# Mixture-of-experts layer: three of 23 tiles added up by token on PE instead of scattered through HBM

**Profile.** The page is one execution under the profiler, slowest core; times in us unless marked ns, Lnnn a source line. Parts: engine busy times, 40 slices in busy tenths (PEclk is TensorE's granted clock), DMA queues, the critical chain, the costliest instruction groups (busy, mean ns, idle before and its releaser), DMA issues.

```text
span 112.3 us, 2288 instructions
## 1 busy us (share of the span) xinstructions
PE 87.8 (78%) x744; PEld 83.1 (74%) x744; DVE 50.3 (45%) x160; ACT 40.9 (36%) x119; POOL 57.0 (51%) x72
## 2 busy tenths in 40 slices
PE   0459999857998789999999999999999999700000
PEld 0448997536997579999999999999999999600000
DVE  5759699779952133333333333333333333600291
ACT  3287803199752033333333333333333333100260
POOL 7459900640007777777777777777533333340000
PEclk9999999999999999999999999999999999995555
DMA  2984999616054447678886998877766100003613
GB/s 64 264 343 88 356 385 420 254 16 197 0 187 126 159 149 274 197 159 242 282 279 127 194 347 237 277 255 220 242 197 222 42 24 16 0 0 118 255 73 114
DMA packets 7172, 20.78 MB, mean 185 GB/s; under 512 B 1542, under 2 KB 1930, under 8 KB 7033
## 3 DMA queue, kind: packets, MB, share of 16 engines
q1 hardware_dynamic: 5161, 17.41, 45.8%
q0 software_dynamic: 1440, 2.50, 10.3%
q10 hardware_dynamic: 560, 0.73, 1.9%
HBM read 18.53 MB, written 2.56 MB: 188 GB/s over the span
## 4 chain that ended last, share of the span: by engine, by line
PE 68%; DVE 13%; DMA 9%; issue 4%; ACT 2%; POOL 1%; POOLq 0%; ACTq 0%; DVEq 0%
PE ps_g L838 18%; PE ps_u L845 18%; PE ps_out L859 16%; DMA y_back<-y_d 4%; DMA tok<-tok_d,get_at 3%; PE ps_out L825 2%; DMA y_d<-y_sb,put_at 2%; PE ps_x L784 2%; PE ps_x L712 2%; PE ps_g L745 2%; PE ps_x L768 2%; PE ps_x L821 2%; DVE o_sb L705 1%; DVE pick_slot L606 1%; PE ps_u L726 1%
## 5 line engine op out<-in xcount | busy, mean ns | idle before, releaser
L376 POOL DMA_INDIRECT y_d<-y_sb,put_at x23 | 22.6, 984 | 17.1 <-ACT y_sb L456 13.4
L370 POOL DMA_INDIRECT tok<-tok_d,get_at x21 | 20.9, 995 | 15.7 <-DVE get_at L663 9.6
L838 PE MATMUL ps_g<-tok_t,w_ring 128*128 128x128 f32 x184 | 24.7, 277 | 1.2 <-DVE tok_t L592 1.2
L859 PE MATMUL ps_out<-wd_all,hid_t 128*128 (+1 forms) x184 | 24.5, 276 | 1.0 <-ACT y_sb L456 1.0
L592 DVE COPY tok_t<-ps_out 128x128 f32<-128x128 f32 x21 | 6.1, 292 | 40.7 <-PE ps_out L825 40.7
L845 PE MATMUL ps_u<-tok_t,w_ring 128*128 128x128 f32 x184 | 24.3, 275 | 0.0
L838 PEld LDWEIGHTS ps_g<-tok_t,w_ring 128*128 128x128 f32 x184 | 22.4, 192 | 1.9 <-DVE tok_t L592 1.8
L859 PEld LDWEIGHTS ps_out<-wd_all,hid_t 128*128 128x128 f32 x184 | 22.4, 192 | 1.4 <-issue 0.7
L845 PEld LDWEIGHTS ps_u<-tok_t,w_ring 128*128 128x128 f32 x184 | 22.4, 192 | 0.0
L436 ACT ACTIVATE relu_g<-ps_g 128x512 f32<-128x512 f32 x23 | 13.7, 597 | 19.1 <-PE ps_g L838 19.1
L671 DVE TENSOR_TENSOR hid_t<-relu_g,ps_u 128x512 f32<-128x512 f32 x23 | 15.6, 678 | 3.0 <-PE ps_u L845 3.0
(11 more groups left out here) (130 smaller groups left out, 93.6 us busy)
## 6 DMA issues: line engine op xcount, KB each, us to landing
w_ring<-w_gate_up SPq DMA_DIRECT2D x23, 512.0 KB, 3.8
wd_all<-w_down SPq DMA_DIRECT2D x1, 2048.0 KB, 7.7
ctx_sb<-ctx_rows SPq DMA_DIRECT2D x2, 512.0 KB, 5.0
x_sb<-x_rows SPq DMA_DIRECT2D x2, 256.0 KB, 5.8
tok_d<-xr SPq DMA_DIRECT2D x2, 256.0 KB, 3.3
y_back<-y_d SPq DMA_DIRECT2D x1, 512.0 KB, 4.6
y_back<-y_d ACTq DMA_DIRECT2D x1, 512.0 KB, 5.0
out<-o_sb SPq DMA_DIRECT2D x2, 256.0 KB, 2.0
```

The source lines that it names most:

```text
L370: nc.gpsimd.indirect_dma_start(out=tok[:, j, :], out_offset=None, in_=tok_d, in_offset=bass.IndirectOffsetOnAxis(ap=get_at[:, j:j + 1], ax ...
L376: nc.gpsimd.indirect_dma_start(out=y_d, out_offset=bass.IndirectOffsetOnAxis(ap=put_at[:, j:j + 1], axis=0), in_=y_sb[:, j, :], in_offset= ...
L838: last = nc.tensor.matmul(ps_g[j % 2][:, c * P:(c + 1) * P], w_ring[:, j % RING, c * P:(c + 1) * P], tok_t[:, j % 3, :], start=True, stop= ...
L859: last = nc.tensor.matmul(ps_out[1][:, 0:D], hid_t[:, j % 2, c * P:(c + 1) * P], wd[:, c * D:(c + 1) * D], start=(c == 0), stop=(c == FC - 1))
```

**Timings so far.**

| quantity | value |
|---|---|
| time, median of 3 runs | 115.69 us (115.37 to 115.75) |
| the profiled execution's own time | 113.98 us |
| its span in the trace | 112.3 us |
| PE busy | 87.8 us (78% of the span) |
| DVE busy | 50.3 us (45%) |
| ACT busy | 40.9 us (36%) |
| POOL busy | 57.0 us (51%) |
| granted TensorE clock, mean | 0.951 |
| DMA traffic | 20.78 MB, 185 GB/s |

**Task.**

```python
def ffn(x1):                                   # x = x1 + ffn(layernorm(x1))
    xt = layernorm(x1).reshape(T, D)
    scores = softmax(xt @ Wr.T)                # [T, 8]
    k_scores, k_ids = top_k(scores, 2)
    k_w = k_scores / (k_scores.sum(-1) + eps)
    combine = sum(one_hot(k_ids, E) * k_w[..., None], axis=1)
    g = einsum('td,efd->etf', xt, Wg)
    u = einsum('td,efd->etf', xt, Wu)
    out_e = einsum('etf,edf->etd', relu(g) * u, Wd)
    return einsum('te,etd->td', combine, out_e)
```

**Modification.** Tiles 20 to 22 are no longer scattered. DVE multiplies, for each token and choice, the choice's weight with the one-hot of its tile, in three bf16 parts that add up to the float32 value. PE gathers these by slot with sixteen matmuls against `in_row`, and DVE sums the parts to `slot_weight`. ACT scales the late tiles' rows with it where it copies them. DVE makes a one-hot `slot_token` (slot by token) for each late tile; PE multiplies it with the scaled rows and sums over the three tiles in the two banks of `ps_x`. DVE adds these sums at the end. Since the places of the late slots in `y_d` are not written any more, `y_d` is first filled with zeros by four DMAs on the queue of SP. Both read-backs are now issued by SP, and four buffers share memory with older ones.

```diff
--- before.py
+++ after.py
@@ -33,6 +33,9 @@
 NT = (TOP * T + E * (P - 1)) // P
 
 DIRECT = 2
+
+LATE = 3
+PARTS = 3
 MORE = T // P - 1
 RING = 4
 LN_EPS = 1e-5
@@ -69,7 +72,6 @@
         x_sb = sb("x_sb", [P, B, D])
         x_t = sb("x_t", [P, B * S])
         ctx_sb = sb("ctx_sb", [P, B, CW])
-        ctx_sq = sb("ctx_sq", [PL, B, CW])
         patch = sb("patch", [PL + 1, B, D])
         ctx_ss = sb("ctx_ss", [PL, B])
         ctx_ms = sb("ctx_ms", [PL, B])
@@ -161,9 +163,22 @@
         hid_t = sb("hid_t", [P, 2, F])
         y_sb = sb("y_sb", [P, NT, D])
         y_back = sb("y_back", [P, TOP, B, D])
-        y_first = sb("y_first", [P, B, D])
-        y_second = sb("y_second", [P, B, D])
-        o_sb = sb("o_sb", [P, B, D])
+
+        ctx_sq = y_back[:].rearrange("p k b d -> p (k b d)")
+        y_first = x_h
+        y_second = xr
+        o_sb = x_sb
+        zeros = sb("zeros", [P, 512])
+        token_i = sb("token_i", [P, B, S], I32)
+        token_id = sb("token_id", [P, B * S])
+        no_slot = sb("no_slot", [P, LATE])
+        late_id = sb("late_id", [P, LATE])
+        slot_token = sb("slot_token", [P, LATE, B * S])
+        late_weight = sb("late_weight", [P, KB, LATE])
+        rest1 = sb("rest1", [P, KB, LATE])
+        rest2 = sb("rest2", [P, KB, LATE])
+        weight_part = sb("weight_part", [P, KB, PARTS, LATE], BF16)
+        slot_weight = sb("slot_weight", [P, LATE])
 
         desc = con[:, C_DESC:C_DESC + E].rearrange("p (a e) -> p a e", a=1).to_broadcast([P, B, E])
 
@@ -243,6 +258,14 @@
         hid_done = sem("hid_done")
         y_done = sem("y_done")
         y_ready = sem("y_ready")
+        token_ready = sem("token_ready")
+        zero_ready = sem("zero_ready")
+        y_zeroed = sem("y_zeroed")
+        part_ready = sem("part_ready")
+        slot_weight_ps = sem("slot_weight_ps")
+        slot_weight_ready = sem("slot_weight_ready")
+        slot_token_ready = sem("slot_token_ready")
+        late_ps = sem("late_ps")
         second_ready = sem("second_ready")
         out_ready = sem("out_ready")
 
@@ -280,6 +303,11 @@
             for j in range(RING, E):
                 sp.wait_ge(u_done, j - RING + 1)
                 sp.dma_start(w_ring[:, j % RING, :], w_gate_up[j, :, :]).then_inc(ring_in[j % RING], 16)
+
+            sp.wait_ge(zero_ready, 1)
+            zv = y_d.rearrange("(c p r) d -> c p (r d)", c=4, p=P)
+            for c in range(4):
+                sp.dma_start(zv[c, :, :], zeros[:]).then_inc(y_zeroed, 16)
             sp.wait_ge(expert_ready, 1)
             for j in range(E, NT):
                 e = sp.value_load(expert_of[j:j + 1, 0:1], min_val=0, max_val=E - 1)
@@ -288,9 +316,10 @@
                              ).then_inc(ring_in[j % RING], 16)
 
             yv = y_d.rearrange("(k s b) d -> k s b d", k=TOP, b=B)
-            sp.wait_ge(put_done, 16 * NT)
-            sp.dma_start(y_back[:, :, seqs(0), :].rearrange("p k b d -> p k (b d)"),
-                         yv[:, :, seqs(0), :].rearrange("k s b d -> s k (b d)")).then_inc(y_in[0], 16)
+            sp.wait_ge(put_done, 16 * (NT - LATE))
+            for h in range(HALVES):
+                sp.dma_start(y_back[:, :, seqs(h), :].rearrange("p k b d -> p k (b d)"),
+                             yv[:, :, seqs(h), :].rearrange("k s b d -> s k (b d)")).then_inc(y_in[h], 16)
             ov = out.rearrange("s (b d) -> s b d", b=B)
             for h in range(HALVES):
                 sp.wait_ge(out_ready, h + 1)
@@ -357,6 +386,8 @@
             pool.wait_ge(rstd_ready, HALVES + 1)
             nc.gpsimd.tensor_tensor(shift[:], mean_n[:], rstd[:, 1, :], ALU.mult).then_inc(shift_ready, 1)
 
+            nc.gpsimd.iota(token_i[:], pattern=[[1, B], [B, S]], base=0, channel_multiplier=0).then_inc(token_ready, 1)
+
 
             nc.gpsimd.indirect_dma_start(
                 out=tok[:, 0, :], out_offset=None, in_=x_rows.rearrange("s (b d) -> (s b) d", b=B),
@@ -371,7 +402,8 @@
                     out=tok[:, j, :], out_offset=None, in_=tok_d,
                     in_offset=bass.IndirectOffsetOnAxis(ap=get_at[:, j:j + 1], axis=0),
                     bounds_check=T - 1, oob_is_err=False).then_inc(tok_in[j], 16)
-            for j in range(NT):
+            pool.wait_ge(y_zeroed, 64)
+            for j in range(NT - LATE):
                 pool.wait_ge(y_ready, j + 1)
                 nc.gpsimd.indirect_dma_start(
                     out=y_d, out_offset=bass.IndirectOffsetOnAxis(ap=put_at[:, j:j + 1], axis=0),
@@ -387,7 +419,7 @@
 
                 act.wait_ge(ctx_half[h], 16)
                 for b in range(h * HB, (h + 1) * HB):
-                    nc.scalar.activation(ctx_sq[:, b, :], ctx_sb[0:PL, b, :], ACT.Square, accum_out=ctx_ss[:, b:b + 1]
+                    nc.scalar.activation(ctx_sq[0:PL, b * CW:(b + 1) * CW], ctx_sb[0:PL, b, :], ACT.Square, accum_out=ctx_ss[:, b:b + 1]
                                          ).then_inc(ss_ready, 1)
 
             act.wait_ge(winc_ps, 1)
@@ -453,17 +485,19 @@
             def copy_y(j):
 
                 act.wait_ge(y_done, j + 1)
-                nc.scalar.activation(y_sb[:, j, :], ps_out[1][:, 0:D], ACT.Copy).then_inc(y_ready, 1)
+                if j < NT - LATE:
+                    nc.scalar.activation(y_sb[:, j, :], ps_out[1][:, 0:D], ACT.Copy).then_inc(y_ready, 1)
+                else:
+                    at = j - (NT - LATE)
+                    act.wait_ge(slot_weight_ready, 1)
+                    nc.scalar.activation(y_sb[:, j, :], ps_out[1][:, 0:D], ACT.Copy, scale=slot_weight[:, at:at + 1]
+                                         ).then_inc(y_ready, 1)
 
             for j in range(NT):
                 if j + 1 < NT:
                     relu(j + 1)
                 copy_y(j)
 
-            yv = y_d.rearrange("(k s b) d -> k s b d", k=TOP, b=B)
-            act.wait_ge(put_done, 16 * NT)
-            act.dma_start(y_back[:, :, seqs(1), :].rearrange("p k b d -> p k (b d)"),
-                          yv[:, :, seqs(1), :].rearrange("k s b d -> s k (b d)")).then_inc(y_in[1], 16)
             act.wait_ge(weight_ready, 1)
             for h in range(HALVES):
                 act.wait_ge(y_in[h], 16)
@@ -505,6 +539,7 @@
             nc.vector.memset(seq_cols[:], 0.0).then_inc(zeros_ready, 1)
             nc.vector.memset(seq_rows[:], 0.0).then_inc(zeros_ready, 1)
             nc.vector.memset(mix[96:P, :, :], 1.0).then_inc(zeros_ready, 1)
+            nc.vector.memset(zeros[:], 0.0).then_inc(zero_ready, 1)
             dve.wait_ge(iota_ready, 1)
             nc.vector.tensor_copy(t1[:], t1_i[:])
             step(nc.vector.tensor_copy(p1[:], p1_i[:]))
@@ -682,6 +717,41 @@
                 chain(nc.vector.reciprocal(weight[:, 0, :], den[:]))
                 nc.vector.tensor_tensor(weight[:, 1, :], ex2[:], weight[:, 0, :], ALU.mult).then_inc(weight_ready, 1)
 
+            def split_weights():
+
+
+                late = slice(NT - LATE, NT)
+                dve.wait_ge(weight_ready, 1)
+                chain(nc.vector.tensor_tensor(
+                    late_weight[:], in_tile[:, :, late],
+                    weight[:].rearrange("p k (b a) -> p (k b) a", a=1).to_broadcast([P, KB, LATE]), ALU.mult))
+                chain(nc.vector.tensor_copy(weight_part[:, :, 0, :], late_weight[:]))
+                chain(nc.vector.tensor_tensor(rest1[:], late_weight[:], weight_part[:, :, 0, :], ALU.subtract))
+                chain(nc.vector.tensor_copy(weight_part[:, :, 1, :], rest1[:]))
+                chain(nc.vector.tensor_tensor(rest2[:], rest1[:], weight_part[:, :, 1, :], ALU.subtract))
+                nc.vector.tensor_copy(weight_part[:, :, 2, :], rest2[:]).then_inc(part_ready, 1)
+
+            def late_slots():
+
+
+                late = slice(NT - LATE, NT)
+                dve.wait_ge(token_ready, 1)
+                at = step(nc.vector.tensor_copy(token_id[:], token_i[:].rearrange("p b s -> p (b s)")))
+                chain(nc.vector.tensor_scalar(no_slot[:], put_at[:, late], float(TOP * T), float(T), ALU.is_ge, ALU.mult))
+                chain(nc.vector.tensor_tensor(late_id[:], no_slot[:], get_at[:, late], ALU.add))
+                dve.wait_ge(dve_step, at)
+
+            def match_tokens(at):
+
+                nc.vector.tensor_scalar(slot_token[:, at, :], token_id[:], late_id[:, at:at + 1], None, ALU.is_equal
+                                        ).then_inc(slot_token_ready, 1)
+
+            def sum_parts():
+
+                dve.wait_ge(slot_weight_ps, 1)
+                nc.vector.reduce_sum(slot_weight[:], ps_x[0][:, 0:PARTS * LATE].rearrange("p (c j) -> p j c", c=PARTS),
+                                     AX_X).then_inc(slot_weight_ready, 1)
+
             hidden(0)
             for e in range(2, DIRECT):
                 match_rank(e)
@@ -692,18 +762,32 @@
                     copy_tokt(j + 2)
                 if j + 2 != DIRECT and j + 1 < NT:
                     hidden(j + 1)
-            weigh_choices()
-
```

(53 more changed lines are left out.)

**Estimate beforehand.** The prediction took PE, then a serial tail of scatter, read-backs, scaling, adding and storing, to bound the kernel. DVE ending at 104.9 against 109.81 gave 4.9 less, 0.3 was given back: 111.1 us, range 110.0 to 112.8.

**Effect.** Faster: a run takes 4.9% less time than it did.

The change makes the kernel faster: 109.06 us (108.42 to 110.01, 4 executions) against 115.53 us for the kernel before, a ratio of 0.9506 with a 95% interval of 0.9451 to 0.9561. That is 6.5 us between these medians. The ratio leaves out executions more than 1.5 per cent above the fastest one of the same kernel, and by it the gain is 5.7 us (5.1 to 6.3 by the interval). The range that was forecast began at 110.0, so the change gave more than the prediction allowed. Of the kernel after it is the other way round: the profiled one, at 110.01, is the longest of its four.

What follows compares the result with a forecast made beforehand.

Steps and rivals of the forecast that it cites:

- What the scatter of tile 19 frees: Kernel's tail: tile 19's scatter lands near 94.1, 7.2 earlier; read-back starts near 95.0 and lands by 100.2.
- What PE's end costs: PE after tile 21's end at 97.3: 1.8 per late tile and down 0.9, ending at 103.6.
- What sets the end now: End: DVE scales the read-back to 102.1 with ACT beside it, then four adds, ending at 104.9 against 109.81.
- The 0.3 us given back for stores close together: End of the kernel: 0.3, an estimate, given back for the two stores now close together.
- What the front costs: Ahead of the last tiles: zeros memset 0.45 and slot-weight matmuls 0.41, moving PE's end of tile 21 by 0.9.
- The zeros memset of DVE: First chain, on DVE: half as wide as the mix memset of 0.91, so 0.45 added.
- The zeros in the weight queue: Weight queue: the zeros, 1 MB, are two weight loads' worth, which the ring of four should just absorb.
- The way to end slower that the prediction named: Tile loop and read-back: PE starved by over 6 us, read-backs serial (4.6 more), about 117.5; slower given 0.04.
- The sum (4.6 us less): Whole kernel: DVE ends 4.9 earlier, less 0.3 given back for the stores; forecast time 111.1 us.

Runs made afterwards that it cites:

- the second comparison: The kernel after, unchanged, timed again against the kernel before on the same chip: 108.9 us (108.63 to 108.96), ratio 0.9488 (0.941 to 0.9566).

**Why the prediction was right in its mechanism and wrong in its size.**

The main cause of the gain is that the read-back of the scattered tiles no longer waits for the last tile. In the kernel before, the last tile's copy, its scatter (2.13 us) and the read-back (4.58) ran one after another with PE idle. In the kernel after, the read-back is issued at 95.98, 5.2 us before the last tile's rows are ready, and lands beneath PE's remaining work. With everything of the change kept but the read-back made to wait for the last tile, the kernel took 113.86 us instead of 108.9 to 109.1. By the ratios to the kernel before (0.990 against 0.951 and 0.949) some 4.5 to 4.8 of about 5.7 us are this overlap.

Below, the front is what lies ahead of the moment at which PE has finished the up product of the last tile, tile 22 (95.46 in the trace before, 97.24 in the trace after), and the end is what lies behind it.

- **What the scatter of tile 19 frees: right.** The prediction had the read-back start 1.4 us ahead of that moment and land 5.2 after its start, of which its row gives 4.58 and the rest is not worked out. It started 1.3 ahead, and its second half had landed 4.9 after its start. The read-backs on one queue did not run one after the other: the halves landed 3.3 and 4.4 us from their issue, against 4.6 and 5.0 on two queues before. The Trainium skill, "Trainium Kernel Development and Optimization", section "Key Constraints", says that DMAs from the queues of SP, ACT and POOL run on the same 16 DMA engines, and that issuing from several saves only issue time. These traces agree: all was in 4.9 us after the first issue on one queue, and 5.0 on two.
- **What PE's end costs: the duration was right.** The prediction had PE finish 7.2 us after the same moment, and it took 7.15 (each late tile 1.79 us). It does not bind, if only by half a microsecond (PE ends at 104.39, DVE's last add begins at 104.9): with the one-hot matmuls of tiles 21 and 22 left out the kernel took 109.38 us, no less than the 108.9 with them, and the end was as long (10.95 us).
- **What sets the end now: right in the sum, incomplete in the reason.** The prediction took DVE's scaling and its four adds. The chain has ACT instead: ACT works in order, so it copies tile 22 (100.85) before it scales a half that had landed at 99.3, and its 2.44 us of scaling are on the chain, with DVE's last adds of 0.70 and 0.69 behind them. For the end as a whole, 11.3 us were forecast, and 11.0 and 10.9 measured, against 16.8 before. The 0.3 us given back for stores close together were mis-sized: from DVE's last add to the end of the span it is 2.6 us now and was 2.5.
- **What the front costs: too high.** The sixteen matmuls that gather the weights took 0.39 us, as forecast (0.41). The zeros memset of DVE (0.48) was booked with 0.45 and cost nothing: DVE's conversion of the mask, which comes behind it, ended at 3.65 us in the trace after and at 3.71 in the trace before. With all the added work kept and the old end put back, the kernel took 115.50 us against 114.86, so 0.6 in all (0.5 by the ratio), against 0.9 forecast. The zeros in the weight queue starved nothing: PE is busy for 52.00 of the 52 us from 45 to 97, although the median weight load lands after 4.8 us instead of 3.8. The way to end slower that the prediction named (PE starved by 6 us, the read-backs one after the other for 4.6 more) did not come about in either part, and its 117.5 is not the sum of these parts, which on top of 111.1 is 121.7.
- **What failed: two terms of the sum, and the base that it was taken from.** The memset was priced at 0.45 us and cost nothing, and the stores were priced at 0.3 and cost 0.1. The sum (4.6 us less) was read from an execution of 113.98 us and taken off a median of 115.69; taken off 113.98 it gives 109.4, and 109.06 was measured. Executions of the kernel before run from 113.57 to 115.8 us, and the range was too narrow for that. The end is 16.7 to 16.8 us in every trace with the old end, short or long, so the difference lies in the front: in the one trace of a long execution with the old end (115.47 us, with the change's added work in it) the front was 1.5 us longer than in the trace that the sum was read from, and only 0.4 of this was the new matmuls. Most of the rest is sixteen matmuls of the first stage, at 12 to 15 us, which took 2.80 us instead of 1.85 at the lower level of TensorE's clock.

In numbers: 4.6 forecast, 0.45 for the memset that cost nothing and 0.3 for the stores and the end make 5.4 us. The measured difference of medians is 6.5 us in the first four executions of each kernel and 6.2 in the second comparison, with intervals of ratio from 0.9451 to 0.9561 and from 0.941 to 0.9566. Of 5.4 us alone the ratio would be 0.953, which lies in both.

The mean granted clock of single executions tells where the remaining 0.8 to 1.1 us come from. Of 48 executions of the kernel before, 19 have 0.950 to 0.955 and a median of 114.28 us, and 29 have 0.927 to 0.943 and a median of 115.1. Of the kernel after, seven of eight have 0.992 to 1.0 and a median of 108.89, and the eighth has 0.981 and took 110.01. Its trace has a stretch of lower clock in the front (22.2 to 25.6 us), and so has the trace of the long execution above (clock 0.939); the traces of the kernel before with 0.951 and 0.954, and that of the kernel after with 0.995, have none. Between the executions of the higher clock the difference is 114.28 - 108.89 = 5.4 us, what the corrected sum gives. So most of the rest goes with the share of executions in the lower group, 29 of 48 before against 1 of 8 after. The changed front as such does not keep such a stretch away: in four variants of the changed kernel that share it (old end, delayed read-back, one late tile, two late tiles' matmuls left out) 19 of 34 executions are in the lower group. Why the kernel after had it only once in eight isn't settled by these runs, chance included.

**What to carry to other kernels.**

Where a kernel ends in a chain of a scatter to memory, a read-back and a reduction, let the last few tiles take another way into the sum, one that stays on the chip, and size their number so that scatter and read-back land while the last tiles are computed. One late tile brought 1.0 us here and three brought nearly 6, although each cost PE 1.8 us, since PE had been idle in that time. Three is also about the limit in this kernel: PE now ends half a microsecond before it would bind, and a fourth would cost it another 1.8 (an estimate from these rows; not run). Before taking a sum off a median, set the profiled execution's own time beside it: here they were 1.7 us apart, of a miss of 2.0.

**What the runs showed that was not expected.**

The same sixteen float32 matmuls of the first stage took 1.85 us in the profiled execution of before, 2.80 with the old end and the added work, 2.94 in the first trace of after, and 2.29 in its second. In the first trace of after their median was 421 ns and that of their weight loads 333, against 275 and 192 before. Rows of that trace (ns, lowest, median and highest; us, first and last start):

```profile
L829 PEld LDWEIGHTS ps_g<-w_in_c,x_t x16: 192/333/337, 12.6 to 15.6; 128*128 128x128 f32 x16
L829 PE MATMUL ps_g<-w_in_c,x_t x16: 274/421/421, 12.8 to 15.7; 128*128 128x128 f32 x16
```

Matmuls of the same shape stand on one other line at two times of that trace:

```profile
L796 PE MATMUL ps_x<-ident,x_sb x8: 415/421/474, 9.3 to 12.6; 128*128 128x128 f32 x8
...
L796 PE MATMUL ps_g<-ident,x x8: 272/272/276, 18.4 to 19.2; 128*128 128x128 f32 x8
```

The page shows a granted clock of 1.00 there, but this is no record: the first clock record of that trace begins at 15.32 us, and the page takes the time ahead of it for full speed. The matmuls tell otherwise. Each of the sixteen that starts before 15.1 us takes 421 ns, one at 15.15 takes 361, and those from 15.35 on take 275. In all eight traces the change from 421 to 275 ns falls on the first clock record, which lies between 11.7 and 15.4 us (before 12.5 and 13.0, after 15.3 and 13.8, old end with the added work 14.5). Where a record does give the lower level (0.5 from 25.4 to 28.8 us in the trace shown last below), matmuls of this shape again take 421 ns and their weight loads 333 (medians). So the clock stood at its lower level of 1.2 GHz until then and rose to 2.4, in the first trace of after with PE busy without a gap since 9.0 us, and how long these sixteen matmuls take depends on when it rose. The Trainium skill, "TensorE: Matmul & The Clock Gate", section "What's actually happening", says that the point of this transition varies by 500 ns either way. The traces agree that it varies between executions of one kernel, and in the kernel after by more, 1.5 us.

The clock can also fall again while PE is busy. In the first trace of after it fell from 1.00 to the lower level at 22.2 us and was back at 25.6 (0.52 on average from 22.0 to 25.5), with PE busy through all of it and with one gap of 0.25 us in the 10 us ahead. The second trace of the same kernel has 1.00 throughout. All four traces in which the clock rose at 14.5 us or later have such a fall, at 21.4 to 22.3 us. It cost little there, because it fell on filler matmuls: from the end of the router's product to the first matmul behind the choice of experts it is 3.4 us in the slow trace (21.68 to 25.04) and 3.3 in the other (20.88 to 24.18). Where it falls on needed work it costs more. In the trace without the one-hot matmuls of tiles 21 and 22 the low stretch lay from 25.4 to 28.8 us, and the sixteen matmuls that gather the tokens of tile 0 took 3.53 us:

```profile
25.12 3.53 PE L905 MATMUL ps_x<-pick_slot,xr 128*128 128x128 f32 x16 [0.58 <-DVE pick_slot L641]
```

In the second trace of after, at a clock of 1.00, they took 2.02:

```profile
26.21 2.02 PE L905 MATMUL ps_x<-pick_slot,xr 128*128 128x128 f32 x16 [0.58 <-DVE pick_slot L641]
```
